# Six-layer perceiver block: the shared expert's result in the gate and up banks, and the second cross attention with its row constant added to the row maxima alone

**Profiler page.** One profiled execution on the slowest core, in us unless ns is written; L12 is line 12 of the kernel. 1 busy time (PEld: TensorE's weight loads), 2 busy tenths in 40 slices (PEclk: granted clock), 3 DMA queues, 4 the chain that ended last, 5 costly groups with the idle time before them and its releaser, 6 DMA issues.

```text
span 611.1 us, 10514 instructions
## 1 busy us (share of the span) xinstructions
PE 557.0 (91%) x3988; PEld 446.2 (73%) x3988; DVE 351.0 (57%) x720; ACT 255.0 (42%) x475; POOL 126.3 (21%) x159
## 2 busy tenths in 40 slices
PE   5999999399889999999999979898989899999996
PEld 4646654276778788888888863566845688999996
DVE  3353347888853745445545566331267646978775
ACT  3242347656412345544554331331154522455551
POOL 3000000578730235444545300000120000000000
PEclk9999999699996899999999998999999988999998
DMA  8978814000101022233222204978000000777860
GB/s 336 439 292 374 338 54 108 34 1 2 53 2 54 0 87 83 74 100 103 82 75 100 69 1 159 428 289 346 1 1 1 1 1 9 261 238 256 268 207 35
DMA packets 16129, 81.95 MB, mean 134 GB/s; under 512 B 5976, under 2 KB 5984, under 8 KB 11488
## 3 DMA queue, kind: packets, MB, share of 16 engines
q1 hardware_dynamic: 16096, 81.49, 36.2%
HBM read 79.88 MB, written 1.61 MB: 133 GB/s over the span
## 4 chain that ended last, share of the span: by engine, by line
PE 54%; issue 19%; DVE 12%; POOL 9%; ACT 3%; DMA 2%; POOLq 0%; SPq 0%; DVEq 0%; ACTq 0%
PE ps L1597 8%; PE ps L2023 6%; PE ps L1632 6%; PE ps L2035 5%; PE ps L1827 4%; PE ps L1743 3%; POOL WG_L L584 3%; POOL WD_L L588 3%; PE ps L1878 2%; PE ps L1772 2%; PE ps L1618 2%; PE ps L2011 2%; PE ps L2001 2%; DVE extra L1175 1%; PE ps L1515 1%
## 5 line engine op out<-in xcount | busy, mean ns | idle before, releaser
L1254 DVE TENSOR_TENSOR big<-ps,big 128x512 f32<-128x512 f32 x34 | 22.2, 686 | 67.2 <-ACT big L869 67.2
L584 POOL TENSOR_TENSOR WG_L<-big,WG_H 128x1024 fp32r<-128x1024 f32 x17 | 40.8, 2400 | 82.7 <-ACT WG_H L856 82.7
L1827 PE MATMUL ps<-XT_H,WG_H 128*128 128x512 f32 x136 | 54.7, 402 | 3.2 <-POOL WG_L L584 2.1
L1827 PE MATMUL ps<-XT_L,WG_H 128*128 128x512 f32 x136 | 53.8, 396 | 0.0
L1827 PE MATMUL ps<-XT_H,WG_L 128*128 128x512 f32 x136 | 53.5, 394 | 0.0
L1743 PE MATMUL ps<-big,ident 128*128 128x128 f32 x240 | 39.0, 306 | 15.0 <-POOL big L566 14.8
L1632 PE MATMUL ps<-CTX_N,big 128*64 128x256 f32 (+1 forms) x416 | 46.9, 381 | 5.9 <-issue 5.2
L1743 PEld LDWEIGHTS ps<-big,ident 128*128 128x128 f32 x240 | 32.1, 199 | 24.5 <-POOL big L566 21.7
L1597 PE MATMUL ps<-CTX_T,big 128*64 128x512 f32 (+1 forms) x256 | 48.0, 525 | 0.0
L1632 PEld LDWEIGHTS ps<-CTX_N,big 128*64 128x64 f32 (+1 forms) x416 | 34.5, 137 | 15.9 <-issue 7.4
L2023 PE MATMUL ps<-big,CTX_T 128*128 128x128 f32 x352 | 42.7, 281 | 0.8 <-DVE big L1444 0.8
(11 more groups left out here) (307 smaller groups left out, 1235.6 us busy)
## 6 DMA issues: line engine op xcount, KB each, us to landing
CTX_T<-in_w_ffn SPq DMA_DIRECT2D x22, 1024.0 KB, 5.1
CTX_N<-in_ctx_n SPq DMA_DIRECT2D x5, 3328.0 KB, 12.8
CTX_T<-in_ctx_t SPq DMA_DIRECT2D x5, 3202.0 KB, 13.7
big<-in_w_ffn SPq DMA_DIRECT2D x17, 512.0 KB, 3.7
big<-in_w_ffn SPq DMA_DIRECT2D x17, 256.0 KB, 2.7
CTX_N<-in_ctx_n SPq DMA_DIRECT2D x1, 2048.0 KB, 9.8
W<-in_w_small SPq DMA_DIRECT2D x1, 2048.0 KB
CTX_N<-in_ctx_n SPq DMA_DIRECT2D x1, 1280.0 KB, 12.2
```

The costliest lines, as they stand in the source:

```text
L584: pool.tensor_tensor(WG_L[r], WG[r], WG_H[r].bitcast(F32), ALU.subtract).then_inc(wg_low, 1)
L1254: dve.tensor_tensor(G[:, m], ps[:, 2 * m + 1], G[:, m], ALU.mult).then_inc(h0_done, 1)
L1827: last = pe.matmul(dst, w, x, start=(k == 0), stop=(k == len(terms) - 1))
```

**Timings so far.**

| what | before |
|---|---|
| median of 3 runs | 612.03 us |
| the profiled execution's own time, and its span | 612.96 us, 611.1 us |
| TensorE busy, mean granted clock | 557.0 us (91%), 0.966 |
| VectorE, ScalarE, GpSimd busy | 57%, 42%, 21% |
| chain that ended last | PE 54%, issue 19%, DVE 12%, POOL 9% |
| end of the fourth layer, from 441.58 us: one tile's statistics, the next tile's addition | 0.43 us, 0.41 us |
| last transposes of XN in the fourth layer's norm end | 363.19 us |
| XT out of banks 6 and 7 (ScalarE, VectorE) | 0.60 us, 0.69 us |
| queries from XT, two on VectorE | 0.54 us each |

**Reference program.**

```python
# third layer: 16 routed experts, weighted by combine, and one shared expert
h = silu(x @ w_gate) * (x @ w_up);  ye = h @ w_down
y = einsum('bsed,bse->bsd', ye, combine)
y = y + (silu(x @ shared_gate) * (x @ shared_up)) @ shared_down

# fourth layer: encoder_hc is x normalized, decoder_hq the context (8 x 1601 x 256)
w1, w2, w3 = (w_sim[:d], w_sim[d:2 * d], w_sim[2 * d:])
Sim = (encoder_hc @ w1)[:, :, None] + (decoder_hq @ w2)[:, None, :] \
    + einsum('bid,bjd->bij', encoder_hc * w3, decoder_hq) + b_sim[0]
A = softmax(Sim, axis=2)
hq_hat = einsum('bij,bjd->bid', A, decoder_hq)
Batt = softmax(max(Sim, axis=2), axis=1)
hc_bar = einsum('bi,bid->bd', Batt, encoder_hc)
feats = concatenate([encoder_hc, hq_hat, encoder_hc * hq_hat, encoder_hc * hc_bar])
return feats @ W_qv + b_qv
```

**Change tried.** Three things change. The down product of the shared expert is written to banks 0 to 3, one row tile to a bank; each tile is signalled by itself, and VectorE adds it to X and takes its statistics before the next one. In the fourth layer the queries are formed by ScalarE and VectorE out of banks 6 and 7 ahead of the copies of XT, and the scores wait for them alone. The row constant is no longer added to the scores, which are copied; its products are spread behind the transposes of row tiles 0, 1 and 2, and it is added to the row maxima before `row_weights`. Beside these, the maximum of the first row tile is taken bank by bank, the additions of `b_qv` to X stand behind the first scores, and 12 products keep TensorE busy in this norm instead of 10.

```diff
+CONSTANTS = ((0, 1), (2,), (3,), ())
@@ ScalarE
-                norm(3, ACT.Exp)
+                deviation(3, ACT.Exp)
+                act.wait_ge(ln_tr, halves_to(3) - 1)
+                act.activation(QT[:, 0], ps[:, 6], ACT.Identity, scale=cols[:, C_S3:C_S3 + 1],
+                               bias=cols[:, C_S2:C_S2 + 1]).then_inc(qt_a, 1)
+                turned_norm(3)
                 cross(1)
@@ VectorE, cross, scores(p)
-                            dve.tensor_scalar(prob[p % 2][:, at], ps[:, j, 0:w], crow[:, i:i + 1], None,
-                                              ALU.add).then_inc(sc_taken, 1)
+                            dve.tensor_copy(prob[p % 2][:, at], ps[:, j, 0:w]).then_inc(sc_taken, 1)
+                        if p == 0:
+                            dve.wait_ge(sc_taken, KB4 * k + j + 1)
+                            ins = dve.reduce_max(bankmax[:, j:j + 1], prob[p % 2][:, at], axis=AX.X)
+                            ins.then_inc(vec, 1)
+                            n[0] += 1
                     dve.wait_ge(sc_taken, KB4 * (k + 1))
-                    chain(dve.reduce_max(mx[:, i:i + 1], prob[p % 2], axis=AX.X))
+                    if p == 0:
+                        dve.wait_ge(vec, n[0])
+                        chain(dve.reduce_max(mx[:, i:i + 1], bankmax, axis=AX.X))
+                    else:
+                        chain(dve.reduce_max(mx[:, i:i + 1], prob[p % 2], axis=AX.X))
@@ VectorE, cross, finish(p)
                     else:
+                        if p == LASTT - 1:
+                            chain(dve.tensor_scalar(crow, ps[:, 6, D:D + NT], rows[:, R_SIM:R_SIM + 1], None, ALU.add))
                         if p:
                             dve.wait_ge(on_ready, p)
                         dve.tensor_scalar(hq, ps[:, 6, 0:D], rec[:, p:p + 1], None, ALU.mult).then_inc(pv_taken, 1)
@@ VectorE, cross
                 scores(0)
+                if s:
+                    behind_first()
@@ VectorE, the shared expert
-                weigh(E0, 2 * E0)
                 for i in range(NT):
+                    dve.wait_ge(d_ready, 2 * E0 + i + 4)
+                    dve.scalar_tensor_tensor(X[:, i], ps[:, i, 0:D], cw[:, i, E0:E0 + 1], X[:, i],
+                                             ALU.mult, ALU.add).then_inc(y0_taken, 1)
                     dve.wait_ge(y0_taken, 4 * E0 + 1 + i + 1)
                     statistics(i)
@@ VectorE, the fourth layer
-                norm(3)
-                dve.wait_ge(ln_xt, halves_to(3))
-                for c in range(DC):
-                    dve.tensor_scalar(QT[:, c], XT[:, c], cols[:, C_S3 + c:C_S3 + c + 1],
-                                      cols[:, C_S2 + c:C_S2 + c + 1], ALU.mult, ALU.add).then_inc(pj_v, 1)
-                dve.wait_ge(cr_ready, 2)
-                chain(dve.tensor_scalar(crow, ps[:, 6, 0:NT], rows[:, R_SIM:R_SIM + 1], None, ALU.add))
-                for i in range(NT):
-                    chain(dve.tensor_tensor(X[:, i], X[:, i], rows[:, R_QV:R_QV + D], ALU.add))
-                chain(dve.memset(bmask, 0.0))
+                normalize(3)
+                dve.wait_ge(ln_tr, halves_to(3))
+                dve.tensor_scalar(QT[:, 1], ps[:, 7], cols[:, C_S3 + 1:C_S3 + 2], cols[:, C_S2 + 1:C_S2 + 2],
+                                  ALU.mult, ALU.add).then_inc(qt_v, 1)
+                turned_norm(3)
+
+                def behind_first():
+                    for i in range(NT):
+                        chain(dve.tensor_tensor(X[:, i], X[:, i], rows[:, R_QV:R_QV + D], ALU.add))
+                    chain(dve.memset(bmask, 0.0))
 
                 def row_weights():
+                    dve.tensor_tensor(mx, mx, crow, ALU.add).then_inc(mx_ready, 1)
@@ TensorE, cross
+                def row_constants(p):
+                    if p == 0:
+                        pe.wait_ge(ln_xt, halves_to(3))
+                    for i in CONSTANTS[p]:
+                        for c in range(DC):
+                            pe.matmul(ps[:, 6, D + i:D + i + 1], XT[:, c, P * i:P * (i + 1)],
+                                      cols[:, C_S1 + c:C_S1 + c + 1], start=(c == 0), stop=(c == DC - 1))
...
-                        pe.wait_ge(mx_ready, 2 * NT)
+                        pe.wait_ge(mx_ready, 2 * NT + 1)
                         pe.transpose(ps[0:NT, 0, 0:P], mx, ident[:]).then_inc(small_pe, 1)
...
                         last.then_inc(pt_ready, 1)
+                    if k:
+                        pe.wait_ge(pv_taken, k)
+                    if s:
+                        row_constants(p)
                     pe.wait_ge(ld_cn[k % 2], 16 * LOADS_N[k])
                     pe.wait_ge(pt_taken, 4 * k + 4)
-                    if k:
-                        pe.wait_ge(pv_taken, k)
@@ TensorE, down(e, r)
-                    pe.wait_ge(y0_taken, 4 * e + 1)
+                    own_banks = isinstance(e, int) and e == E0
+                    if not own_banks:
+                        pe.wait_ge(y0_taken, 4 * e + 1)
...
-                        last = three(ps[:, 4 + i // 2, D * (i % 2):D * (i % 2 + 1)], lambda c: HT_H[r][:, c, q],
+                        dst = ps[:, i, 0:D] if own_banks else ps[:, 4 + i // 2, D * (i % 2):D * (i % 2 + 1)]
+                        last = three(dst, lambda c: HT_H[r][:, c, q],
...
-                        if i % 2:
+                        if i % 2 or own_banks:
                             last.then_inc(d_ready, 1)
@@ TensorE, the fourth layer
-                norm(3)
-                for i in range(NT):
-                    for c in range(DC):
-                        last = pe.matmul(ps[:, 6, i:i + 1], XT[:, c, P * i:P * (i + 1)],
-                                         cols[:, C_S1 + c:C_S1 + c + 1], start=(c == 0), stop=(c == DC - 1))
-                last.then_inc(cr_ready, 1)
-                pe.wait_ge(pj_v, 7)
+                norm(3, wait=False, warmed=12)
+                pe.wait_ge(qt_a, 1)
+                pe.wait_ge(qt_v, 1)
                 cross(1)
```

More of the change, by code:

```diff
@@ L161, in perceiver @@
         hq = cut(12402, D)
+        bankmax = cut(12660, KB4)
         battv = batt.rearrange("p (a b) -> p a b", a=2)
@@ L297, in perceiver @@
         cr_ready = sem("cr_ready")
+        qt_a, qt_v = sem("qt_a"), sem("qt_v")
         sc_ready, sc_taken = sem("sc_ready"), sem("sc_taken")
@@ L1014, in third, with cross @@
                 dve.tensor_tensor(F3[:, :, q], XT[:, :, q], HQT[:, :, q], ALU.mult).then_inc(third_ready, 1)
-            def cross(s, row_weights=None):
+            def cross(s, row_weights=None, behind_first=None):
                 def scores(p):
@@ L1308, in row_weights @@
                                       ALU.mult).then_inc(bt_ready, 1)
-                cross(1, row_weights)
+                cross(1, row_weights, behind_first)
                 dve.wait_ge(small_pe, 2)
@@ L1515, in keep_warm, with norm @@
                     pe.matmul(ps[:, bank, 0:P], ident[:], ident[:], start=True, stop=True)
-            def norm(k, wait=True):
+            def norm(k, wait=True, warmed=10):
                 if k:
-                    keep_warm(10)
+                    keep_warm(warmed)
                 for i in range(NT):
```

**After the run.** New time over old: 0.9885, so faster.

The kernel takes 606.28 us after the change (median of 4 runs, 605.46 to 610.59) against 612.75 us before (4 runs, 611.75 to 617.21): ratio 0.9885, 95% interval 0.9849 to 0.9922. Timed again beside the experiments it took 609.47 us (7 runs) against 613.82 us (15 runs), ratio 0.9928, interval 0.9886 to 0.9971. The forecast was 606.8 us.

The account below looks back on a forecast made before the run. TensorE was taken to set the time, broken by a serial handover between the layers. Gains less what is given back made 2.8 us, the clock another 2.5, together 5.2, hence 606.8 us, between 605.4 and 609.7.

Parts of the forecast that it names:

- Shared expert: Third layer's shared expert: down product starts 0.5 us earlier, VectorE's statistics go tile by tile; 1.3 us gained in all.
- Queries: Fourth layer, ahead of the scores: one operation after the transposes, 2.48 us of row constants leave the path; 2.4 us gained.
- Given back: Inside the cross attention: returning row constants cost 0.5 us, reading them and adding to the maxima about 0.45 us.
- Clock: First scores of the fourth layer: the drop to half clock vanishes with the one-column products, another 2.5 us gained.
- The fall that the prediction feared at the first context product: Slower case: scores stay at half clock, eight narrow matmuls halve it again there, 615.0 us; chance of slower 0.03.

Follow-up runs that it names:

- the cross attention's part alone: The whole change with the shared expert put back as before, 12 products still keeping TensorE busy, against the kernel before: 610.75 us, ratio 0.9947.

**Why the prediction was right, and where its steps were not.**

The main cause of the gain: the path from the third layer's last SiLU to the end of the fourth layer's first scores fell from 29.66 to 23.35 us. Of these 6.3 us, 3.1 are shorter work and waits, and 3.2 are TensorE's clock: in the traces the 64 matmuls of these scores run at a granted clock of 1.00, where TensorE had been at 0.50 for 6.8 us, from the row constants into the scores. 0.6 us is given back later. The forecast of 606.8 us, in the range 605.4 to 609.7, is met by 606.28 us, and by 609.47 us, near its upper end, when timed again. How near 606.28 us came is in part luck: a gain of 1.63 us that was not forecast, in the sixth layer, lies in the trace after as well.

**Shared expert, 1.3 us forecast: right.** Its down product was said to wait only for the low part of its weights, and VectorE to end tile by tile 1.3 us earlier. The trace shows 1.27 us. With this part alone in the kernel the statistics end 8.51 us behind the SiLU, against 9.77 before and 8.50 with the whole change, so the rest of the change neither adds to this gain nor takes from it.

**Queries, 2.4 us forecast: right as a sum, 2.32 measured, but not all of it is work taken off.** The forecast had the queries formed straight after the transposes, in place of the copy, and the row constants (8 products of one column, x16 in the trace) gone from ahead of the scores. Their 2.48 us were counted at their length in the trace before, and part of that was half clock: with the shared expert's part alone the same 16 matmuls ran at full clock in 1.95 us. So 0.5 us of the term belongs to the clock, and 1.8 to the products and the queries together. The query operation was counted as long as the copy of XT (0.60 us on ScalarE, 0.69 on VectorE); forming the queries from PSUM took 0.78 and 0.81 us. The Trainium skill's page ScalarE: Activation LUTs, section "What ACT_TABLE_LOAD costs", says that each per-partition pointer operand of an activation adds about 93 ns; the query's has two, scale and bias, and the trace agrees with 0.78 against 0.60 us for the copy without them.

**Given back, 0.95 us forecast, 0.62 measured.** This was said to be the row constants that return behind the transposes, 0.5 us, and the reading of them and the addition to the maxima, 0.45 us. The mis-sized term is the row constants of the first row tile. They were priced at the half-clock length, 1.24 us against a wait of 0.74. At full clock the 8 matmuls took 0.80 us and fit, at a cost of 0.06 us. Up to the reading of the row constants behind the third context product 0.17 us was lost in all, and that reading ahead of hq cost 0.25 us. The transpose of the maxima, which now waits for the addition to them, holds 0.24 us of the chain where it held 0.11 (L1611 before), and the remaining 0.07 us are spread behind it. The fall that the prediction feared at the first context product did not come: it took 5.82 us, against 5.83 before. These are the lines of the chain of waits after the change, with the reading of the constants (L1070), hq (L1073) and the transpose of the maxima (L1642):

```profile
411.54 0.23 DVE big L1070
...
411.79 0.50 DVE big L1073
...
412.34 0.44 PE ps L1576 x2
412.77 0.24 PE ps L1642
```

**Clock, 2.5 us forecast: the size was right (2.72), the step that names its reason was not.** The prediction had the fall vanish with the one-column products, since the next layer's norm was said to have a longer idle gap and no fall. That reading was wrong. In the kernel before TensorE stands idle for 1.51 us ahead of the transposes of the fourth layer's norm and 0.78 us behind them, and for 0.21 and 0.78 us in the next layer's, so that norm could not rule out idle time as the reason:

```profile
361.77 1.41 PE L1524 MATMUL ps<-ident,XN 128*128 128x128 f32 x8 [1.51 <-DVE XN L1000]
...
446.13 1.41 PE L1524 MATMUL ps<-ident,XN 128*128 128x128 f32 x8 [0.21 <-DVE XN L1000]
448.32 7.13 PE L1544 MATMUL ps<-XT,W 128*128 128x512 f32 x16 [0.78 <-DVE XT L988]
```

Two kernels without any of these products ahead of the scores fell to half clock: the cross attention's part alone (12.68 us for the 64 matmuls) and the whole change with TensorE left idle in the norm (12.41 us). The seven kernels, each read from one execution, the whole change from two; all in us. The last column is an estimate over every timed execution, 2 x (1 - mean granted clock) x span on average, with the number of executions; its standard error is 0.6 us for the kernel before and 0.7 to 1.5 us for the others:

| kernel | idle ahead of the transposes | idle behind them | then, ahead of the scores | 64 matmuls of the first scores | SiLU to the end of the span | at half clock in a whole execution |
|---|---|---|---|---|---|---|
| before | 1.51 | 0.78 | one column, 2.48 | 13.70 | 260.6 | 39.4 (46) |
| shared expert alone | 0.74 | 0.78 | one column, 1.95 | 12.61 | 257.8 | 38.3 (10) |
| cross attention alone | 1.07 | 0.95 | nothing | 12.68 | 256.4 | 33.1 (10) |
| whole change, one-column products put back | 0.29 | 1.00 | one column, 1.98 | 12.50 | 257.0 | 36.5 (10) |
| before, wide products instead | 1.52 | 0.79 | 128 columns, 2.50 | 10.92 | 258.0 | 35.6 (10) |
| whole change, TensorE left idle | 2.97 | 0.95 | nothing | 12.41 | 254.8 | 39.0 (9) |
| whole change, two executions | 0.29, 0.29 | 0.95 | nothing | 10.98, 10.99 | 253.4, 253.4 | 32.6 (11) |

In these traces idle time and one-column products each came with a fall when added to the whole change, and exchanging only the one-column products for wide ones in the kernel before took it away. The last column agrees over many executions: 6.4 and 3.9 us more at half clock with them added, 3.8 us less with the exchange. Only the kernel before, with 1.51 us of idle time and the one-column products, held half clock for 6.8 us here; the four others that fell held it for 3.4. The change takes away both: the shared expert's part and the two more products shorten the idle stretch from 1.51 to 0.29 us, and the row constants leave the path. That it needs both is not shown. Each part alone fell in its one trace, but over ten executions the cross attention's part alone was at half clock as briefly as the whole change (33.1 against 32.6 us). The rows do not give a rule that says when the clock falls.

That the clock's gain is not chance of the traced executions is shown by the last column too: the whole change is at half clock for 6.8 us less than the kernel before. By an estimate, half of that, 3.4 us, is time won where TensorE is waited for. The mean times of the same executions, 614.2 and 608.3 us, differ by 5.9 us, which leaves 2.5 us for work and waits, as much as the traces show for them (1.3 and 1.8 less 0.6). The Trainium skill's page TensorE: Matmul & The Clock Gate, section "Part 1: The HAM clock gate (the "warmup" mystery)", states that the engine's clock follows how busy it was recently, and that the moment at which it rises varies from run to run; the half clock after 2.97 us of idle time agrees with the first. The moments of a fall vary here as well: from 206 to 216 us the two executions of the whole change, one and the same kernel, had granted clocks of 0.83 and 0.66. The cross attention alone, with less idle time than the wide-product kernel and yet a fall, may be a case of this.

**What stays open.** How often each arrangement falls at this place: the traces are single executions, the mean clocks do not say where in an execution it was low, and the timed ratios of all the variants overlap with that of the whole change timed again. The clock at the sixth layer's gates is also open. It gave 1.63 us of the 7.0 us of span; the fall was absent in both executions of the whole change and in the cross attention alone, and present in the five other kernels. Nothing was changed there, and no run here says why. (The column from SiLU to the end of the span holds such falls too, so it is not a measure of the handover alone.) Without it the two traces differ by 5.4 us, near the 5.2 forecast and between the two timed differences of 6.5 and 4.35 us.

**What to carry to other kernels.**

A short handover between two dense stages is worth reading for the granted clock behind it as well as for its own length: here five kernels whose TensorE was idle or busy with one-column products for 2.0 to 4.8 us in all, around the transposes, took 1.4 to 2.7 us more in the dense stage that followed than the whole change, with 1.24 us of idle time. A kernel with 2.3 us of idle time and 128-column products in between did not. Before another stage is taken as the case without a fall, its idle times are to be read from its own rows: here the one chosen had less idle time, not more. Narrow products that nobody needs yet belong behind the transposes of the loop, where TensorE waits for a copy anyway; 0.8 us of them fit a wait of 0.74 us and cost 0.06. A product's price is to be taken from a stretch at full clock, or what the clock adds to it is counted twice.

**What the runs showed of the hardware.**

The half clock behind the handover came in two lengths, 6.8 us in the kernel before and 3.4 us in four other kernels, each in one execution. Two executions of one kernel did not fall alike: from 206 to 216 us the granted clock was 0.83 in one and 0.66 in the other. Sixteen matmuls of one column took 1.95 us at full clock, and 1.98 us where the clock fell in the last 0.3 us, so about as much each (0.12 us) as the 128-column ones at the same place (20 in 2.50 us). Their length does not tell them apart, but the clock afterwards differed.
